# Self attention with TensorE's projection pieces paired in every second block

## What was changed

The same pieces are issued in the same order, except that two stand one after the other in every second block and none in the block behind it. In blocks 12 to 15 the pieces go on alternating between two PSUM banks. `turn_x1` stays where it was, in blocks 1 and 14, and the programs of the other engines are unchanged.

```diff
@@ end_self(b, k)
                 if k == 1 and b > 0:
                     turn_x1(b - 1, 0)
-                if 4 <= k < 8:
+                if k in (4, 6):
                     project_out(b, k - 4)
+                    project_out(b, k - 3)
                 if k == 14:
                     turn_x1(b, 1)
@@ prepare_self(b, k)
-                if k < 4:
-                    project_qk(b, k // 2, k % 2)
-                if 8 <= k < 12:
-                    project_v(b, (k - 8) // 2, k % 2)
-                if k >= 12:
-                    project_qk(b, 2 + k % 2, k // 14)
+                if k in (0, 2):
+                    for d in range(DC):
+                        project_qk(b, k // 2, d)
+                if k in (8, 10):
+                    for t in range(2):
+                        project_v(b, (k - 8) // 2, t)
+                if k in (12, 14):
+                    for i in range(2, 4):
+                        project_qk(b, i, k // 14)
```

## The computation

```python
# self attention: B=8, N=512, C=256, H=16 heads of D=16
qkv = (x @ w_qkv.T).reshape(B, N, 3, H, D)
scores = einsum('bhqd,bhkd->bhqk', q, k) * D ** -0.5 + bias[h, q, k]
out = einsum('bhqk,bhkd->bhqd', softmax(scores), v)
out = out.reshape(B, N, C) @ w_proj.T + b_proj
x = layernorm(x + out)
# then: x = layernorm(x + cross_attention(x, ctx)); x = layernorm(x + routed_ffn(x))
```

## Baseline

| what | before |
|---|---|
| time, median of 3 runs | 993.75 us (993.37 to 994.98) |
| span of the profiled execution | 990.2 us |
| busy, share of the span: TensorE / VectorE / ScalarE | 92% / 70% / 76% |
| window of one self-attention batch, 258.5 to 305.0 us | 46.5 us |
| in it, busy: TensorE / VectorE / ScalarE | 46.41 / 37.45 / 37.49 us |
| ScalarE, exponentials waiting for VectorE's band, 200 to 400 us | 38.4 us in 57 waits |
| TensorE's weight loads for scores waiting for ScalarE, 200 to 400 us | 34.2 us in 92 waits |
| `project_out` (L591), matmul records in 200 to 400 us | 64, mean 422 ns, four to a piece |

### Profiler output for the unedited kernel

How to read it: one execution, slowest core, us unless ns; L and a number is a source line. 1 busy time by engine, 2 the same in 40 slices (tenths; PEclk the granted TensorE clock), 3 DMA queues, 4 the chain that set the end, 5 groups by cost and what they waited for, 6 DMA issues and landing times. The chain is left out here.

```text
span 990.2 us, 17054 instructions
## 1 busy us (share of the span) xinstructions
PE 910.2 (92%) x5535; PEld 506.6 (51%) x5535; DVE 697.2 (70%) x1821; ACT 751.9 (76%) x1417; POOL 333.8 (34%) x349
## 2 busy tenths in 40 slices
PE   5599999999999999999999999999328999999992
PEld 2133444444444433333343334333228999999992
DVE  5277877877887887546666766657706988888883
ACT  1378788887878787899999989998018888888781
POOL 4043222231304021001021222122434667566663
PEclk9599999999999999999999999999559999999997
DMA  8987779987786959789677877960246445364561
GB/s 223 217 215 184 193 177 267 253 203 219 204 203 181 223 165 186 153 140 259 135 137 158 165 139 124 174 146 23 84 135 234 157 152 222 138 229 169 181 234 37
DMA packets 76888, 174.19 MB, mean 176 GB/s; under 512 B 16881, under 2 KB 38055, under 8 KB 66728
## 3 DMA queue, kind: packets, MB, share of 16 engines
q1 hardware_dynamic: 69960, 158.18, 64.7%
q0 software_dynamic: 6496, 14.16, 4.1%
q10 hardware_dynamic: 320, 0.52, 0.1%
HBM read 124.05 MB, written 53.73 MB: 180 GB/s over the span
## 5 line engine op out<-in xcount | busy, mean ns | idle before, releaser
L781 ACT ACTIVATE probs<-sc 128x512 f32<-128x512 f32 x1024 | 530.4, 611 | 110.6 <-DVE sc L874 84.2
L511 PE MATMUL sc<-qst,kst 57*128 57x512 f32 (+1 forms) x1024 | 259.3, 470 | 12.2 <-DMA qst<-s_qk 10.2
L874 DVE TENSOR_TENSOR sc<-sc,strip 128x308 f32<-128x308 f32 (+1 forms) x512 | 192.3, 429 | 98.0 <-PE sc L511 96.5
L523 PE MATMUL ot<-probs,vals 128*32 128x512 f32 x1600 | 214.8, 609 | 0.1
L511 PEld LDWEIGHTS sc<-qst,kst 57*128 57x128 f32 (+1 forms) x1024 | 118.2, 186 | 163.3 <-ACT probs L781 117.8
L1767 ACT ACTIVATE f_h_hi<-f_h_ps,par 128x384 fp32r<-128x384 f32 x104 | 60.6, 583 | 42.0 <-PE f_h_ps L1678 37.8
L1803 DVE TENSOR_TENSOR f_h_lo<-f_h,f_h_hi 128x384 fp32r<-128x384 f32 x104 | 57.9, 556 | 25.3 <-ACT f_h L1768 25.2
L1911 POOL DMA_INDIRECT out<-f_normed,f_put_ids x39 | 56.0, 1435 | 54.0 <-DVE f_normed L1838 45.2
L880 DVE STREAM_TRANSPOSE turned<-ot 128x512 f32<-128x512 f32 x50 | 35.3, 707 | 48.6 <-PE ot L523 44.3
L1898 POOL DMA_INDIRECT home<-s_x,get_ids x45 | 54.1, 1203 | 38.8 <-DMA get_ids<-s_tokens 20.0
L1342 POOL TENSOR_SCALAR veps<-mv_self 128x4 f32<-128x4 f32 x8 | 1.9, 233 | 184.7 <-DVE mv_self L932 184.7
(11 more groups left out here) (181 smaller groups left out, 1669.7 us busy)
## 6 DMA issues: line engine op xcount, KB each, us to landing
s_qk<-w_hi SPq DMA_DIRECT2D x32, 512.0 KB, 7.3
strip<-in_w_all SPq DMA_DIRECT2D x16, 1024.0 KB, 8.6
f_raw<-in_w_all SPq DMA_DIRECT2D x14, 1024.0 KB, 6.1
s_x<-x SPq DMA_DIRECT2D x8, 1026.0 KB, 11.8
kst<-s_qk SPq DMA_DIRECT2D x32, 256.0 KB, 6.2
qst<-s_qk SPq DMA_DIRECT2D x32, 256.0 KB, 7.4
s_x_parts<-split SPq DMA_DIRECT2D x16, 512.0 KB, 3.1
kst<-s_ctx_parts SPq DMA_DIRECT2D x32, 256.0 KB, 6.2
```

The source lines that it names most:

```text
L511: nc.tensor.matmul(sc[j][:], kst[at:at + rows, i, P * c:P * c + P], qst[at:at + rows, i, :], start=True, stop=True).then_inc(scored, 1)
L523: last = nc.tensor.matmul(sums_bank(n, g)[32 * j:32 * j + 32, :], vals[:, c, 4 * g + j, :], probs[:, k % KEPT, j, :], start=(c == 0), stop ...
L781: nc.scalar.activation(probs[:, k % KEPT, j, :], sc[j][:], ACT.Exp, scale=scale).then_inc(exped, 1)
L874: nc.vector.tensor_tensor(sc[j][:, lo:hi], sc[j][:, lo:hi], band_backwards(rank_of(4 * g + j), at, hi - lo), ALU.add).then_inc(biased, 1)
```

## Timing with the edit

Change in run time: +4.3%.

The kernel after the change takes 1038.01 us (median of 4 runs, 1037.16 to 1042.88) against 994.37 us for the kernel before in the same comparison: 43.6 us more, ratio 1.0434 with a 95% interval of 1.0401 to 1.0467. It is slower, inside the predicted range and 6 us above the predicted 1032.

The account below looks back on a forecast made before the run. The loop between TensorE and ScalarE through four score banks was taken to bind self attention. Six full batches gave 33 us, pairs in other batches 7; this 40 was lowered to +38: 1032 us, range 1014 to 1042.

Parts of the forecast that it names:

- the loop of TensorE and ScalarE: Self attention: four score banks bind; scores to next weighing 3.6 us, two blocks 5.5 us, a batch 46.5 us.
- the other side: Self attention: TensorE's own work binds, only saved switches count, 982 us; chance of faster by over 0.2% was 0.05.
- The size of a pair: Two self-attention blocks become 6.2 us, 6.5 with output pieces, against 5.5: 0.7 to 0.8 us more per pair.
- the transposes of block 1: Each batch: they now hide, taking some 0.5 us off the about 6 us that eight pairs cost.
- The saved switch: Second piece of a pair starts without TensorE's switch, about 0.7 us for a 0.9 us one.
- The sum: Whole kernel: 33 us plus 7 us, somewhat less than this 40 taken, giving +38 us.
- Six full batches: Self-attention batches with 8 pairs each: together 33 us more.
- The first batch's six pairs: First self-attention batch: part of the 7 us added to the full batches' 33 us.
- The last self batch and the first cross batch: Two pairs in each of these batches: part of the 7 us added to the full batches' 33 us.
- The 2 us that were taken off: Even blocks: ScalarE's side work is now hidden, so 40 us was lowered to +38 us.

## Afterwards

### Why the prediction was right, and what was off in its sum

**The main cause.** In self attention TensorE hands ScalarE score tiles through four PSUM banks, one block's worth, with VectorE's band add in between. With two projection pieces behind the weighing in one block and none in the next, TensorE is away from the score tiles for 1.0 us of weighing and 1.6 to 1.9 us of pieces; ScalarE, which needs 2.06 us for the four tiles it has, runs dry. In the block without pieces TensorE comes back too soon and waits for the banks. Both engines wait in turn, and the wait of neither covers the other's. ScalarE's wait for tiles in a batch went from 8.6 to 13.7 us, a batch from 46.4 to 51.8 us, and the kernel from 994.4 to 1038.0 us. With all the pairs kept, but each paired block's weighing done in the block behind it, a batch took 45.8 us and the kernel 995.5 us: that shows the cause, since the work was the same and only its spread between the sets of score tiles was evened out.

**That the loop of TensorE and ScalarE binds, and not TensorE's work.** The prediction took this from ScalarE's start, 1.05 us behind the first score tile, its 2.06 us of exponentials, and the next weighing 0.5 us behind their end. It holds. With the first piece of every pair left out of the changed kernel, so that one piece stood in every second block, a batch at full clock took 46.4 us, exactly what it took with a piece in every block. No run shortened ScalarE's exponentials or VectorE's band, so how much each of the two holds of the loop is not shown.

TensorE's row was busy 46.3 of 46.4 us before the change, which seemed to speak for the other side. But the row stays busy through such waits: one score matmul is on record for about 0.49 us, four that wait for nothing end within 0.73 us, and four that each wait for a bank follow one another without a gap in the row for 1.96 us. By the Trainium skill, page "Perfetto Trace Analysis", section "Identifying the Most-Contended Engine", matmul busy share "is not a good measure of how close you are to roofline" (to the engine's peak), and the busy share of the weight loads is one of the two things to use instead. The trace agrees: the weight loads were busy for only 20.2 us of the same 46.4. The same page of the Trainium skill says under "Optimization Strategy" that a gap which repeats on the engine that should be saturated can mean that there isn't enough buffer for the next tile. ScalarE's gap of 2.0 us repeats here once in two blocks; moving the weighing removed it with the same four banks, and whether more banks would too, no run here shows.

**The size of a pair.** Forecast were 6.2 us for two blocks with a projection pair and 6.5 us with an output pair, against 5.5 to 5.65. With output pieces 6.5 us was measured (weighings at 261.07 and 267.59 us), with query pieces 6.2 (90.06 and 96.25 us) and with the first value pieces 6.65 (169.11 and 175.76 us), where the kernel before takes 5.93. By batches the loss per pair is 0.86 us for output pairs (with them alone paired a batch took 48.1 us; the prediction wrote 0.8, where its own rows give 0.85) and 0.6 us on average for the others. Eight pairs were forecast to cost 5.5 us a batch, after 0.5 us was taken off for the transposes of block 1, which stand in an empty block now; 5.4 us was measured. The pairs of blocks 0 to 3 cost 0.9 us together where the others cost 0.7 to 0.9 each, so something is given back there; whether it is the transposes, no run separates.

**The saved switch.** The prediction held that TensorE loses some time when it turns from the weighing to a piece, and that the second piece of a pair is spared it. That piece does take less: a query or key pair takes 1.6 us where two single ones take 1.8. With the weighing moved out of the way a batch takes 45.8 us against 46.4, 0.6 us less; two weighings in a row save as well (1.85 us for both, 1.0 us for a single one), and the run doesn't separate the two savings. The kernel's time doesn't show them (995.5 against 994.5 us, an interval of -0.13% to +0.24%). In its profiled launch, 998.2 us and so one of its slower ones, 3.9 us were saved from the first score tile to the transposes of the last self batch (364.9 against 368.8 us). But the first score tile came 4.2 us later, and behind self attention a stretch of the same work took 21.1 us at a mean granted clock of 0.76 (677.5 to 698.6 us), where the kernel before took 17.2 us at 1.00.

**The sum.** Forecast were +38 us, measured +43.6, and 46.4 us between the two profiled launches. Six full batches, those with all eight pairs, were put at 33 us, and that term is right where the clock is full: 6 times 5.45 is 32.7. The first batch's six pairs got some 4 us and took 4.7, though its first pair ran at the low clock, 3.78 us where the same kind of pair takes 1.98 at the full clock (at 78.14 us). The last self batch and the first cross batch got 3 us and took about 1.7. There too the price of a pair is not clean, as both kernels ran part of the last self batch at the low clock, the kernel before for longer (6.4 us against 3.4); why the first cross batch lost only 0.85 us with two pairs is not shown. The 2 us that were taken off, because ScalarE's copies in even blocks are now hidden, don't show: the undisturbed batch lost 5.45 us, and 5.5 had been forecast before they were taken off. With the pairs in the odd blocks, where those copies are exposed, a batch took 0.5 us more, so the copies may be worth something, but whatever it is, the 5.45 us hold it already. What the sum had no term for is the rest: falls of the clock in two middle batches, about 1.5 us each, and a first score tile that came 3.2 us later. These last two are of the profiled launches; what share of the 43.6 us between the medians they have is not on record. So the path and the price of the full batches were right, and most of what was missed had no term.

**What stays open.** In the profiled launches the first score tile started at 35.6 us after the change against 32.4 before, waiting in both for a load of the query tiles. No instruction ahead of it was changed. The kernel with only output pairs started at 32.7 us and the other three at 35.7 to 36.6. Whether that is chance of the launch or comes from the programs was not tried.

### What to carry to other kernels

When two engines pass tiles through a ring of one block, the side work of the producing engine is free only as far as it fits between two sets of tiles; spread it evenly, and judge the spread by the longest stretch between tile sets, not by the sum. Pairing pieces to save their start-up (0.2 us a pair here) can pay only if something else of the same size leaves that stretch, as the weighing did here, and then the kernel came out even. Read an engine's slack from the waits of its consumer and from what a set of tiles takes with and without a wait (0.73 and 1.96 us), not from its busy share of 99%.

### What the runs showed of the hardware

TensorE's granted clock can fall for a few us in the middle of steady work. In the changed kernel, at 227.5 us, the windows give

```profile
222.00:227.50 5.50, 5.06 (x28) 2.56 (x28) 3.45 (x9) 2.97 (x7) 0.00 (x0) 1.00 1.04 191
227.50:230.90 3.40, 3.40 (x16) 1.67 (x16) 1.74 (x9) 2.03 (x5) 1.49 (x3) 0.51 0.99 146
230.90:236.00 5.10, 4.90 (x31) 2.04 (x30) 3.34 (x10) 3.20 (x7) 2.62 (x3) 0.99 0.60 192
```

and the weighing in it takes twice its time:

```profile
227.56 1.94 PE L523 MATMUL ot<-probs,vals 128*32 128x512 f32 x8
```

In the middle stretch the clock is at 0.51 of full, the 1.2 GHz level, and the batch is 1.5 us longer. Ahead of it TensorE had waited for ScalarE inside its score tiles, as in every second block of this kernel. From 56 us on, where all six kernels run at the full clock, the changed kernel has two more such falls in self attention, at 135 us and, in the last self batch, at 415 us. The kernel before has one, in its last self batch:

```profile
369.60:376.00 6.40, 6.40 (x18) 2.65 (x20) 2.24 (x7) 3.35 (x7) 0.00 (x0) 0.50 1.06 224
```

All six kernels have a fall in the last self batch, where many blocks have no piece. In the batches ahead of it the traces divide. Three kernels have no fall there: the one before, the one with only output pairs, and the one with pairs and the weighing moved; in a batch their weight loads for score tiles waited 5 to 10 us for ScalarE. The three in which they waited 13 to 15 us have at least two falls each: the changed kernel, the one with pairs in odd blocks, and the one with half of the pieces left out (one of its falls made the batch from 176.3 to 223.6 us 0.9 us longer). That is one trace of each kernel. So the falls go with longer pauses of TensorE; that the pauses cause them wasn't tested, and they come in some batches of the same work and not in others.
